# Relative position rows of 192 columns: each half of the queries gets its own columns

## The chip, the cores and the metric

The kernel runs on the 8 cores of one Trainium2 chip, two dies of four cores. The batch of 32 sequences is split, 4 per core, and the cores exchange nothing. The metric is the device time of the slowest core in microseconds (us). Each core has TensorE (PE; its weight loads are listed as PEld), VectorE (DVE), ScalarE (ACT), GpSimd (POOL) and SyncE (SP), which issues nearly all DMAs here.

## What is computed

Two layers of a small gated transformer over x of (32, 128, 256): cross attention to a context, attention with ragged widths, a decayed sum over the context, and attention with relative positions followed by a layer of 32 experts (top 4, evaluated densely here). The change lies in the attention with relative positions, 16 heads of 16 features, 128 queries and keys:

```python
pos = jnp.arange(Ss - 1, -Ss, -1, dtype=src.dtype)
p = (pe @ wp).reshape(2 * Ss - 1, H, HD)
ac = jnp.einsum('bihd,bjhd->bhij', q, k)
bd_full = jnp.einsum('bihd,phd->bhip', q, p)
rel = jnp.arange(Ss)[:, None] - jnp.arange(Ss)[None, :] + (Ss - 1)
bd = bd_full[:, :, jnp.arange(Ss)[:, None], rel]
att = jax.nn.softmax((ac + bd) * scale, axis=-1)
```

Of the 255 relative positions a query i only needs 128 neighbouring ones, and each query's window starts one further than that of the query before. Queries 0 to 63 together need 191 positions, and so do queries 64 to 127.

## The kernel before, in words

Work is cut into steps: one step is one layer for one of the core's 4 sequences, in the order cross (4 steps), ragged (4), relative (4). A step's heads are handled in units of four heads; a relative step has 4 units. The order of the work on each engine is not written by hand: `timetable()` simulates the stages with a table of durations, priorities and banks, and each engine then issues its stages in that fixed order. An engine never takes a later stage before an earlier one. The expert weights are staged by DMA, scaled and split into two f16 parts (L583, L661, L668, L1033) beside the attention. The experts of the first two sequences (L898 and L919, with DVE's L1266 and L1279) begin while the last two sequences are still in attention; the experts of all sequences then run to the end.

The relative positions go this way, for each unit u of a sequence b:

- `rel_products` (L778 to L791), twice per unit: TensorE multiplies the queries of two heads with the table of 256 positions (255 and one of padding) in f16 terms that are split for accuracy. Each product has 64 rows in the array, 128 queries as stationary columns and 256 moving columns. Both heads fill one PSUM bank, `bF`, 512 columns wide. The bank is used by every step of this kind, so the next one waits for the copy.
- `rel_copy` (L992 on ScalarE) copies the bank into half of `relrow[u]`, a row of 4 heads by 256 f32 for each query. There are four such row buffers; two are `rel_rows` and two lie in `cross_weights`, whose weights are no longer needed by then. The traces name the copies by either.
- `store_rel` (L589, issued by SP) stores the unit's rows, 512 KB, to `rel_scratch` in DRAM.
- `load_shifted` (L599, SP) waits for that store and loads 128 of the 256 columns of each row, with a row step one element short, so that each query's window starts one column earlier than that of the query before. It writes `rel_shifted` (`bd`), 256 KB. SP issues in order: while it waits for a store, nothing behind it is issued.
- `scores` (L813, TensorE) makes the content scores from the same `qk_stack`, `add_shifted` (L1190, VectorE) adds them onto `bd` once the load has landed, L1197 takes the maxima, L1001 (ScalarE) the exponentials, L824 the transposes, L836 the products with v.

In all: 32 product steps (64 products), 32 copies, 16 stores, 16 loads, 16 additions.

Of the kernel before, what the change touches and what calls it, by code (L numbers as in the profile page):

```python
# [18 lines left out]
F32, F16 = mybir.dt.float32, mybir.dt.float16  # L19
ACT = mybir.ActivationFunctionType  # L20
# [5 lines left out]
B, S, D = 32 // CORES, 128, 256  # L26
# [7 lines left out]
RELP = 256  # L34
TERMS = 4
STAGES = 4
STACKS = 2
PICKS = 4
RELS = 4
# [98 lines left out]
    return max((j for j in range(k) if bank(j, *i) == bank(k, *i)), default=-1)  # L138


HASTE = [-6000, 0, 2000, 1000, -6000, 0, 6000, -6000, 3000, 1000, 2000, 4000]

EXPERTS = ("hidden", "hid_high", "hid_low", "outputs", "added")
# [32 lines left out]
def timetable():  # L176
# [158 lines left out]

    urgency = {key: way[key] + (0 if key[0] in EXPERTS + WEIGHTS else HASTE[key[1]]) + STAGE_HASTE.get(key[0], 0) for key in stages}
    moved = 16500
# [81 lines left out]
def build(nc, a, out):  # L419
    with ExitStack() as ctx:  # L420
        def sb(name, shape, dt=F32):
            return ctx.enter_context(nc.sbuf_tensor(name, shape, dt))

        def sem(name):
            return ctx.enter_context(nc.semaphore(name))
# [21 lines left out]
        pos_parts, pos = sb("pos_parts", [P, 2, KT * RELP], F16), sb("pos_stack", [P, GROUPS, KT, RELP], F16)  # L447
# [14 lines left out]
        own, own_bias = sb("own_rows", [P, 2, 2]), sb("own_bias", [P, 2, 2, KT])  # L462
        parts, stack = sb("qk_parts", [P, 2, 2, 2, KT * S], F16), sb("qk_stack", [P, STACKS, 2, GROUPS, KT, S], F16)
        pr, prT = sb("probs", [P, 2, 4, S]), sb("probsT", [P, 2, 4, S])
        nmax = sb("neg_max", [P, 2, 4])
        rel_new, bd = sb("rel_rows", [P, 2, 4, RELP]), sb("rel_shifted", [P, 4, 4, S])

        rel_old = weights[CROSS][:].rearrange("p w k d -> p (w k d)").rearrange("p (u h r) -> p u h r", u=2, h=4)
        relrow = [rel_new[:, 0], rel_new[:, 1], rel_old[:, 0], rel_old[:, 1]]
# [28 lines left out]
        bF, psD, psF = banks[REL_BANK], banks[4][:, 0:D], banks[4]  # L498
# [13 lines left out]
            return psum[:, score_banks(k)[i % len(score_banks(k))], i // len(score_banks(k)) * S:(i // len(score_banks(k)) + 1) * S]  # L512

        pos_scratch = nc.dram_tensor("pos_scratch", (P, TERMS, KT * RELP), F16, kind="Internal")
        rel_scratch = nc.dram_tensor("rel_scratch", (B, 4, S, 4, RELP), F32, kind="Internal")


        x_loaded, ctxT_loaded, ctx_loaded = sems("x_loaded", 2), sems("ctxT_loaded", 2), sem("ctx_loaded")
# [14 lines left out]
        rel_done, rel_copied = sem("rel_done"), sem("rel_copied")  # L533
        rel_summed = sem("rel_summed")
        rel_stored, rel_loaded = sems("rel_stored", 4), sems("rel_loaded", 4)
# [11 lines left out]
        rows_of = lambda w: w.rearrange("(k p) n -> p k n", p=P)  # L547
        spread = lambda vec: vec.rearrange("(o n) -> o n", o=1)
        tv = a["ctxT"].rearrange("b (k p) s -> p b k s", p=P)

        with nc.Block() as block:
            @block.sync
            def _(sp):
# [32 lines left out]
                def store_rel(n, u):  # L586
                    b = batch(n)
                    sp.wait_ge(rel_copied, 8 * b + 2 * u + 2)
                    sp.dma_start(rel_scratch[b, u], relrow[u % RELS]).then_inc(rel_stored[u], 16)  # L589

                def load_shifted(n, u):

                    b = batch(n)
                    sp.wait_ge(rel_stored[u], 16 * (b + 1))

                    if b:
                        sp.wait_ge(probs_ready, unit_index(step(RELATIVE, b - 1), u) + 1)
                    src = bass.AP(rel_scratch, (b * 4 + u) * 4 * S * RELP + S - 1, [[4 * RELP - 1, S], [RELP, 4], [1, S]])
                    sp.dma_start(bd[:, u], src).then_inc(rel_loaded[u], 16)  # L599

                def store_positions():
                    sp.wait_ge(pos_split, 1)
# [96 lines left out]
            def _(pe):  # L699
# [74 lines left out]
                def half(p):  # L774

                    return slice(p * (P // 2), (p + 1) * (P // 2))

                def rel_products(n, h):  # L778

                    j = 8 * (batch(n)) + h  # L780
                    if j == 0:
                        pe.wait_ge(pos_loaded, 16)
                    b = batch(n)
                    if h < 2:
                        pe.wait_ge(stack_filled, PICKS * b + h + 1)
                    if j == 0:
                        pe.wait_ge(probs_ready, FIRST_STACK)
                    wait(pe, rel_copied, j)
                    for i, (r, t, p, head) in enumerate(members(n, h // 2)[2 * (h % 2):2 * (h % 2) + 2]):
                        ins = nc.tensor.matmul(bF[:, i * RELP:(i + 1) * RELP], stack[half(p), b % STACKS, 0, r, t, :], pos[half(p), r, t, :], start=True, stop=True)  # L790
                    ins.then_inc(rel_done, 1)  # L791

                def scores(n, u):
# [137 lines left out]
            def _(act):  # L931
# [52 lines left out]
                def rel_copy(n, h):  # L984
                    b, u, i = batch(n), h // 2, h % 2
                    act.wait_ge(rel_done, 8 * b + h + 1)

                    if b:
                        act.wait_ge(rel_stored[u], 16 * b)
                    elif u >= 2:  # L990
                        act.wait_ge(o_done, step(CROSS, B - 1) + 1)
                    nc.scalar.activation(relrow[u % RELS][:, 2 * i:2 * i + 2, :], bF.rearrange("p (h r) -> p h r", h=2), ACT.Copy).then_inc(rel_copied, 1)  # L992

                def exps(n, u):
                    k, b = unit_index(n, u), batch(n)
# [67 lines left out]
            def _(dve):  # L1063
# [122 lines left out]
                def add_shifted(n, u):  # L1186
                    k, b = unit_index(n, u), batch(n)
                    dve.wait_ge(scores_done, k + 1)
                    dve.wait_ge(rel_loaded[u], 16 * (b + 1))
                    nc.vector.tensor_tensor(bd[:, u], banks[score_banks(k)[0]].rearrange("p (h s) -> p h s", h=4), bd[:, u], ALU.add).then_inc(rel_summed, 1)  # L1190

                def maxima(n, u):
# [154 lines left out]
```

## Time and profile before

| | before |
|---|---|
| median of 3 runs | 275.28 us (274.01 to 275.68) |
| the profiled execution's own time | 275.6 us |
| its span (slowest core, core 4) | 273.8 us |
| spans of the 8 cores | 266.5 to 273.8 us |
| busy: PE / DVE / ACT / POOL | 238.3 / 212.2 / 153.1 / 109.9 us |
| L790, the 64 products with the positions | 12.7 us busy |
| L992, the 32 copies | 19.0 us busy |

Busy time is the time in which an engine has an instruction in flight; matmuls are pipelined, so a busy PE may be waiting for the end of one. The span of a core runs from its first to its last instruction. Times in the rows are us from the start of the core's span. The kernel's time is that of the slowest core. The relative steps lie between about 109 and 185 us.

### The profile page before, as it was taken

Reading aid. Unit: us, or ns where it says so; the run is one execution under the profiler, and the core shown is the slowest. Engines: PE = TensorE matmul, PEld = TensorE weight load, DVE = VectorE, ACT = ScalarE, POOL = GpSimd, SP = SyncE. Lnnn points to the kernel's source line nnn. Section 1 sums busy time; section 2 is a strip of 40 time slices with the busy share of each in tenths; the row PEclk is TensorE's granted clock in tenths of the full one; section 3 lists DMA queues with packets and bytes.
Section 4 is the critical chain, followed back from the end, with each engine's and each line's share of the span. In section 5 each row is a group of like instructions: output and inputs, shape, how many; then the busy total and the mean of one; then the engine's idle time right before and its main releaser. Section 6 shows DMA issues by size and latency. Waiting matters only on the chain.

```text
span 273.8 us, 6188 instructions; the slowest of 8 cores (266.5 to 273.8 us)
## 1 busy us (share of the span) xinstructions
PE 238.3 (87%) x2008; PEld 184.5 (67%) x2008; DVE 212.2 (78%) x562; ACT 153.1 (56%) x535; POOL 109.9 (40%) x156
## 2 busy tenths in 40 slices
PE   0578999997979867979869879999999999999993
PEld 0556876775767656645545746778787789888882
DVE  1267558788898986878876556897998999988886
ACT  2055569797648737779988587572641151221210
POOL 4037699999988996797620010000000200000000
PEclk9999999999989989999995699999999999999999
DMA  7999656530513222576664055544000001000001
GB/s 121 298 241 280 206 116 178 145 79 23 134 43 114 73 82 78 160 218 206 156 219 152 12 192 147 168 151 143 12 2 4 0 2 41 0 0 4 2 0 38
DMA packets 29214, 29.01 MB, mean 106 GB/s; under 512 B 2176, under 2 KB 25984, under 8 KB 29056
## 3 DMA queue, kind: packets, MB, share of 16 engines
q1 hardware_dynamic: 28752, 28.55, 36.4%
q8 instruction: 17, 0.28, 0.4%
q14 instruction: 13, 0.11, 0.2%
q10 hardware_dynamic: 432, 0.08, 0.1%
HBM read 19.18 MB, written 9.44 MB: 105 GB/s over the span
## 4 chain that ended last, share of the span: by engine, by line
PE 46%; DVE 17%; issue 10%; ACT 10%; POOL 8%; DMA 6%; DVEq 0%; SPq 0%; ACTq 0%
PE bank L898 12%; PE bank L919 11%; PE bank L724 7%; ACT probs L1001 5%; PE bank L806 3%; DVE t L1279 3%; PE bank L824 3%; DMA ctxT<-in_ctxT 3%; DMA rel_shifted<-rel_scratch 2%; POOL keys_lo L668 2%; PE bank L836 2%; DVE q_own L1266 2%; DVE probsT L1208 1%; POOL vals_staged L661 1%; DMA rel_scratch<-rel_rows 1%
## 5 line engine op out<-in xcount | busy, mean ns | idle before, releaser
L1279 DVE SCALAR_TENSOR_TENSOR t<-bank,gate,t 128x256 f32<-128x256 f32 x124 | 52.5, 476 | 4.8 <-PE bank L919 4.6
L1053 ACT ACTIVATE q_own<-bank 128x512 f16<-128x512 f32 x32 | 19.0, 595 | 54.7 <-PE bank L919 33.4
L919 PE MATMUL bank<-vals_hi,q_own 128*128 128x256 f16 x256 | 47.7, 273 | 0.4 <-DVE q_own L1266 0.3
L638 POOL TENSOR_TENSOR var<-mean_var,eps 128x1 f32<-128x1 f32 x28 | 6.7, 238 | 97.4 <-DVE mean_var L1098 97.2
L1001 ACT ACTIVATE probs<-bank,neg_max 128x128 f32<-128x128 f32 x96 | 33.7, 364 | 19.5 <-DVE neg_max L1202 18.5
L919 PE MATMUL bank<-vals_lo,q_own 128*128 128x256 f16 x128 | 34.9, 273 | 0.0
L824 PE MATMUL bank<-shape_constants,probs 128*128 128x128 f32 x160 | 26.4, 290 | 4.3 <-DVE probsT L1208 2.3
L1001 ACT ACTIVATE probs<-rel_shifted,neg_max 128x128 f32<-128x128 f32 x64 | 24.8, 393 | 6.4 <-DVE neg_max L1197 6.4
L919 PEld LDWEIGHTS bank<-vals_hi,q_own 128*128 128x128 f16 x256 | 25.1, 98 | 4.0 <-DVE q_own L1266 0.6
L898 PE MATMUL bank<-x2T_hi,keys_hi 128*128 128x256 f16 x128 | 24.4, 272 | 1.3 <-DVE q_own L1266 1.3
L824 PEld LDWEIGHTS bank<-shape_constants,probs 128*128 128x128 f32 x160 | 19.0, 148 | 9.6 <-issue 4.3
L1208 DVE COPY probsT<-bank 128x512 f32<-128x512 f32 x28 | 19.1, 683 | 7.4 <-PE bank L824 6.5
L898 PE MATMUL bank<-x2T_hi,keys_lo 128*128 128x256 f16 x128 | 24.4, 273 | 0.0
L898 PE MATMUL bank<-x2T_lo,keys_hi 128*128 128x256 f16 x128 | 24.4, 272 | 0.0
L1266 DVE SCALAR_TENSOR_TENSOR q_own<-bank,q_own 128x512 f16<-128x512 f32 x32 | 21.9, 683 | 2.4 <-ACT q_own L1053 2.2
L1202 DVE TENSOR_REDUCE neg_max<-bank 128x4 f32<-128x512 f32 x24 | 16.4, 687 | 9.2 <-PE bank L806 8.9
L806 PE MATMUL bank<-k_all,q_own 32*128 32x128 f32 (+1 forms) x192 | 17.0, 326 | 3.7 <-DVE k_all L1176 3.7
L836 PE MATMUL bank<-probsT,v 128*32 128x128 f32 x320 | 20.0, 285 | 0.3 <-DVE probsT L1208 0.2
L1001 ACT ACTIVATION_READ_ACCUMULATOR probs<-bank,neg_max 128x1 f32 x96 | 19.5, 203 | 0.0
L806 PEld LDWEIGHTS bank<-k_all,q_own 32*128 32x128 f32 (+1 forms) x192 | 12.6, 209 | 8.8 <-issue 6.2
L640 POOL TENSOR_TENSOR rstd<-var,minushalf 128x1 f32<-128x1 f32 x28 | 15.9, 568 | 2.2
L668 POOL TENSOR_TENSOR keys_lo<-keys_staged,keys_hi 128x512 f16<-128x512 f32 x12 | 14.4, 1203 | 2.1 <-ACT keys_hi L1033 2.1
(142 smaller groups left out, 532.1 us busy)
## 6 DMA issues: line engine op xcount, KB each, us to landing
rel_scratch<-rel_rows SPq DMA_DIRECT2D x8, 512.0 KB, 4.0
rel_shifted<-rel_scratch SPq DMA_DIRECT2D x16, 256.0 KB, 3.9
rel_scratch<-cross_weights SPq DMA_DIRECT2D x8, 512.0 KB, 4.0
keys_staged<-in_keys SPq DMA_DIRECT2D x24, 128.0 KB, 3.0
vals_staged<-in_values SPq DMA_DIRECT2D x12, 256.0 KB, 4.2
cross_weights<-in_cross_weights SPq DMA_DIRECT2D x2, 512.0 KB, 8.4
ragged_weights<-in_ragged_weights SPq DMA_DIRECT2D x1, 1024.0 KB, 15.4
relative_weights<-in_relative_weights SPq DMA_DIRECT2D x2, 512.0 KB, 6.4
```

The lines of the kernel that those rows point to most:

```text
L668: nc.gpsimd.tensor_tensor(lo, scaled_w, hi, ALU.subtract).then_inc(lo_split, 1)
L724: ins = nc.tensor.matmul(ps[:, t, :], w[:, k, t * P:(t + 1) * P], src[:, k, :], start=(k == 0), stop=(k == KT - 1))
L806: ins = nc.tensor.matmul(score_part(k, i), q_own[rows, n % 2, p, t, :], k_all[rows, n % 2, t, :], start=True, stop=True)
L824: ins = nc.tensor.transpose(banks[pT_bank(k)][:, i * S:(i + 1) * S], pr[:, k % 2, i, :], m["ident"])
L836: ins = nc.tensor.matmul(psY[32 * r:32 * r + 32, t, :], v[:, b, side, t * P + 32 * r:t * P + 32 * r + 32], prT[:, k % 2, i, :], start=(sid ...
L898: ins = nc.tensor.matmul(banks[hidden_bank(q)][:, j * width:(j + 1) * width], keys[kp][:, k, CHUNK * c + j, :], x2p[xp][:, k, group * widt ...
L919: ins = nc.tensor.matmul(banks[bank][:, t * D:(t + 1) * D], hT[q % 2][hp][:, j * width + t * P:j * width + (t + 1) * P], vals[vp][:, e, :] ...
L1001: ins = nc.scalar.activation(pr[:, k % 2, i, :], own_scores, ACT.Exp, bias=nmax[:, k % 2, i:i + 1], accum_out=sums[:, b, h:h + 1])
L1053: nc.scalar.activation(hT[q % 2][0][:], banks[hidden_bank(q)], ACT.Relu).then_inc(h_hi, 1)
L1208: nc.vector.tensor_copy(prT[:, k % 2], banks[pT_bank(k)].rearrange("p (h s) -> p h s", h=4)).then_inc(pT_copied_dve, 1)
L1266: nc.vector.scalar_tensor_tensor(hT[q % 2][1][:], banks[hidden_bank(q)], 0.0, hT[q % 2][0][:], ALU.max, ALU.subtract).then_inc(h_ready, 1)
L1279: nc.vector.scalar_tensor_tensor(acc[:, b], part, own, acc[:, b], ALU.mult, ALU.add).then_inc(y_added, 1)
```

## The change

The rows have 192 columns (`SEEN = RELP - S // 2`) instead of 256. Queries 0 to 63 use table columns 64 to 255, queries 64 to 127 use columns 0 to 191. Each of TensorE's products becomes two, each with 64 stationary columns (its half of the queries, which also is its half of the output partitions) and 192 moving columns. The copy takes 384 columns instead of 512, the store 384 KB instead of 512 KB. The load moves as many bytes as before, but in two DMAs of 64 partitions each, since the two halves start at the same column again; VectorE's addition waits for both on one semaphore. The row buffers in SBUF keep their place and size, and only their first 768 columns are used. The table of durations and `timetable()` are untouched, so the order of stages on every engine is the same.

```diff
+SEEN = RELP - S // 2
...
-        rel_scratch = nc.dram_tensor("rel_scratch", (B, 4, S, 4, RELP), F32, kind="Internal")
+        rel_scratch = nc.dram_tensor("rel_scratch", (B, 4, S, 4, SEEN), F32, kind="Internal")
...
+        def rel_rows(u):
+
+            return relrow[u % RELS].rearrange("p h r -> p (h r)")[:, 0:4 * SEEN]
...
-                    sp.dma_start(rel_scratch[b, u], relrow[u % RELS]).then_inc(rel_stored[u], 16)
+                    sp.dma_start(rel_scratch[b, u].rearrange("s h r -> s (h r)"), rel_rows(u)).then_inc(rel_stored[u], 16)
...
-                    src = bass.AP(rel_scratch, (b * 4 + u) * 4 * S * RELP + S - 1, [[4 * RELP - 1, S], [RELP, 4], [1, S]])
-                    sp.dma_start(bd[:, u], src).then_inc(rel_loaded[u], 16)
+                    row = 4 * SEEN
+                    for late in range(2):
+                        own = slice(late * S // 2, (late + 1) * S // 2)
+                        src = bass.AP(rel_scratch, ((b * 4 + u) * S + late * S // 2) * row + S // 2 - 1, [[row - 1, S // 2], [SEEN, 4], [1, S]])
+                        sp.dma_start(bd[own, u], src).then_inc(rel_loaded[u], 16)
...
-                        ins = nc.tensor.matmul(bF[:, i * RELP:(i + 1) * RELP], stack[half(p), b % STACKS, 0, r, t, :], pos[half(p), r, t, :], start=True, stop=True)
+                        for late in range(2):
+                            own, first = slice(late * S // 2, (late + 1) * S // 2), (1 - late) * S // 2
+                            ins = nc.tensor.matmul(bF[own, i * SEEN:(i + 1) * SEEN], stack[half(p), b % STACKS, 0, r, t, own], pos[half(p), r, t, first:first + SEEN], start=True, stop=True)
...
-                    nc.scalar.activation(relrow[u % RELS][:, 2 * i:2 * i + 2, :], bF.rearrange("p (h r) -> p h r", h=2), ACT.Copy).then_inc(rel_copied, 1)
+                    nc.scalar.activation(rel_rows(u)[:, 2 * i * SEEN:2 * (i + 1) * SEEN], bF[:, 0:2 * SEEN], ACT.Copy).then_inc(rel_copied, 1)
...
-                    dve.wait_ge(rel_loaded[u], 16 * (b + 1))
+                    dve.wait_ge(rel_loaded[u], 32 * (b + 1))
```

TensorE's rows at one place, from the second unit of the first relative sequence on. The products with the positions are L790 before; L813 (L823 after) are the content scores, L763 (L771) the selection of the f16 terms, L751 and L851 (L759 and L861) projections. Before:

```order
L763 MATMUL bank<-qk_parts,ctxT 128x256 x8
L790 MATMUL bank<-pos_stack,qk_stack 128x256 x2
L813 MATMUL bank<-qk_stack 128x128 x4
L751 MATMUL bank<-relative_weights,xnT 128x256 x2
L790 MATMUL bank<-pos_stack,qk_stack 128x256 x2
L813 MATMUL bank<-qk_stack 128x128 x4
L851 MATMUL bank<-ragged_weights,yT 128x256 x2
```

and after the change, where the products with the positions are L800:

```order
L771 MATMUL bank<-qk_parts,ctxT 128x256 x8
L800 MATMUL bank<-pos_stack,qk_stack 64x192 x4
L823 MATMUL bank<-qk_stack 128x128 x4
L759 MATMUL bank<-relative_weights,xnT 128x256 x2
L800 MATMUL bank<-pos_stack,qk_stack 64x192 x4
L823 MATMUL bank<-qk_stack 128x128 x4
L861 MATMUL bank<-ragged_weights,yT 128x256 x2
```

Nothing changed its place; each step issues four narrower products where it issued two. Over the whole program such a step stands right beside the content scores at ten boundaries, as twice here. SP's rows at the start of the relative positions (after the last staged weights), before:

```order
L589 DMA rel_scratch<-rel_rows 128x1024 x2
L599 DMA rel_shifted<-rel_scratch 128x4x128 x2
L589 DMA rel_scratch<-cross_weights 128x1024 x2
L599 DMA rel_shifted<-rel_scratch 128x4x128
L589 DMA rel_scratch<-rel_rows 128x1024
```

and after:

```order
L594 DMA rel_scratch<-rel_rows 128x768 x2
L607 DMA rel_shifted<-rel_scratch 64x4x128 x4
L594 DMA rel_scratch<-cross_weights 128x768 x2
L607 DMA rel_shifted<-rel_scratch 64x4x128 x2
L594 DMA rel_scratch<-rel_rows 128x768
```

The stores and loads keep their order; each load is two issues.

## Rows read from the trace of the kernel before

**Rows 1.** Spans and mean granted TensorE clock of the cores.

```profile
core 0: 269.4 us, clock 0.981
...
core 4: 273.8 us, clock 0.969
...
core 7: 272.3 us, clock 0.981
```

**Rows 2.** Chain of waits, cores 0, 4 and 7: start, us, what.

```profile
113.67 1.30 POOL keys_lo L668
...
176.19 1.45 PE bank L898 x12
...
114.77 1.30 POOL keys_lo L668
...
180.44 1.45 PE bank L898 x12
...
116.47 1.30 POOL keys_lo L668
...
179.13 1.45 PE bank L898 x12
```

**Rows 3.** Busy by stretch, core 4: PE, PEld, DVE, ACT, POOL, PEclk, DMA share, GB/s.

```profile
120.00:130.00 10.00, 9.37 (x72) 5.39 (x69) 8.39 (x20) 9.79 (x30) 8.49 (x11) 1.00 0.66 214
...
150.00:160.00 10.00, 8.64 (x62) 6.81 (x61) 5.39 (x19) 6.58 (x24) 0.00 (x0) 0.75 0.21 76
...
200.00:210.00 10.00, 9.82 (x107) 7.94 (x108) 8.57 (x21) 4.07 (x13) 0.00 (x0) 1.00 0.00 0
```

**Rows 4.** Chain of waits, core 4, in the relative steps.

```profile
121.30 0.49 ACT cross_weights L992
...
130.62 0.49 ACT rel_rows L992
131.12 3.98 DMA rel_scratch<-rel_rows
135.12 5.18 DMA rel_shifted<-rel_scratch
...
165.51 0.34 PE bank L790 x2
...
179.52 0.49 ACT cross_weights L992
```

**Rows 5.** Groups by form, core 4, 108 to 200 us: busy, mean ns, idle before.

```profile
L992 ACT ACTIVATE cross_weights<-bank 128x512 f32<-128x512 f32 x16 | 9.5, 594 | 1.0 <-PE bank L790 1.0
...
L1017 ACT ACTIVATE rT<-bank 128x256 f32<-128x256 f32 x3 | 1.1, 375 | 0.2
```

**Rows 6.** Timeline of TensorE, core 4: start, us, line, tile, form, count.

```profile
130.87 2.02 PE L724 MATMUL bank<-xnT,relative_weights 128*128 128x128 f32 x16 [0.33 <-ACT xnT L952]
...
173.29 0.39 PE L790 MATMUL bank<-pos_stack,qk_stack 64*128 64x256 f16 x2
173.51 0.38 PE L813 MATMUL bank<-qk_stack 64*128 64x128 f16 x4
...
175.43 0.43 PE L836 MATMUL bank<-probsT,v 128*32 128x128 f32 x8
...
183.14 0.39 PE L790 MATMUL bank<-pos_stack,qk_stack 64*128 64x256 f16 x2
183.50 0.38 PE L898 MATMUL bank<-x2T_hi,keys_hi 128*128 128x256 f16 x2
```

**Rows 7.** DMA issues of the page: tensor, queue, count, KB each, median us to landing.

```profile
rel_scratch<-rel_rows SPq DMA_DIRECT2D x8, 512.0 KB, 4.0
rel_shifted<-rel_scratch SPq DMA_DIRECT2D x16, 256.0 KB, 3.9
...
keys_staged<-in_keys SPq DMA_DIRECT2D x24, 128.0 KB, 3.0
```

**Rows 8.** Line L599, core 4: issue time in ns; and who waited, cores 4, 5.

```profile
L599 SPq DMA_DIRECT2D rel_shifted<-rel_scratch x16: 359/371/985, 117.4 to 189.6; - x16
...
  DVE rel_shifted L1190: 2.9, 3
...
  DVE rel_shifted L1190: 4.4, 3
```

## The prediction

> **What bounds the kernel now.** I read the cores first, then the chain of waits of several cores, then the engines by stretch.
>
> The spans differ by core, and the time is that of core 4 [rows 1]. On every core the chain passes the same two pieces: a split of weights on POOL, early in the relative steps (L668), and the first block of hidden products (L898) of the chain near 180 us [rows 2]. From that block to the end of the span it is 269.4 - 176.19 = 93.2 us on core 0, 273.8 - 180.44 = 93.4 on core 4, 272.3 - 179.13 = 93.2 on core 7 [rows 1, 2]. So the expert stage is a fixed tail: PE is busy 9.82 of 10 us there [rows 3]. What is gained before 180 us comes out at the end one for one, and nothing can be gained later, since the change touches nothing there. Between the two pieces core 0 takes 62.5 us, core 7 62.7, core 4 65.7 [rows 2]. Core 4's extra 3 us are a stall and what follows from it: its chain waits 3.98 us for a store and 5.18 for the load behind it [rows 4], and afterwards TensorE's granted clock is 0.75 in 150 to 160 us, thus at its lower level (1.2 GHz) half the time [rows 3].
>
> In the relative steps no single engine is the bound. In 120 to 130 us ScalarE is, with 9.79 of 10 us busy beside PE's 9.37 [rows 3], and the chain runs along its stages: core 4 has eight full pieces of L992, the copies that the change shortens, six of them from 121.30 to 130.62, one of the last at 179.52 [rows 4]. The pieces of L790 on it are five, each 0.3 to 0.5 us, one of them at 165.51 [rows 4].
>
> **The copies.** A copy of 512 f32 columns takes 0.594 us, one of 256 columns of the same types 0.375 [rows 5]; so 128 columns are (0.594 - 0.375) / 2 = 0.11 us. There are 32 copies: 3.5 us of ScalarE's time in all. What counts is the eight on core 4's chain: **-0.9 us**. The other 24 hide behind other work; if PE or VectorE took less there, some of them would count too, so -3.5 is the far end.
>
> **TensorE's products.** Two products of 256 columns stream in 0.22 us when the next instruction uses the same shape of tile (L790 at 173.29, L813 at 173.51) [rows 6]: 0.11 us for 256 columns, 0.08 for 192. A step has four of these now. The two halves of the queries lie in different columns of the array. If they stream beside each other, a step is 2 x 0.08 = 0.16 us, 0.06 less than now; if one after the other, 0.33, 0.11 more. The trace has no tile of 64 by 64, but the products with v (L836) use four column tiles of 32: eight records, four heads, in 0.43 us, where 16 records of as many columns over the whole array (L724) take 2.02, so that eight would be 1.0 [rows 6]. Column tiles do stream beside each other, with different moving data. I take 0.06 less.
>
> Against this stands a change of tile shape. After L790 the next product starts at 0.22 us where it has the same 64*128 tile, and at 0.36 where it has not (L790 at 183.14, L898 at 183.50) [rows 6]. So a change of shape costs 0.14 us. Before, the scores have the shape of the products with the positions; now they have another one, and at ten boundaries a drain comes in. On core 4's chain one of the five L790 pieces is such a place (165.51). Sum on the chain: 5 x -0.06 + 0.14 = **-0.2 us**; bounds: 5 x -0.06 = -0.3, and, with halves one after the other, 5 x 0.11 + 0.14 = +0.7. Over all 32 steps the two effects nearly cancel (-1.9 and +1.4), so hidden PE work is not relieved. The Trainium skill (TensorEngine Tiling (Array Packing), Key Properties) states that changing the tiling mode drains TensorE, while tiles of one mode run independently. By that rule, without the second half of the statement, the change would only cost; the rows show both halves, and the sum holds either way.
>
> The 64 extra products and weight loads are issued between long ones: eight pairs of L836 fit into 0.43 us [rows 6], so four pairs in a step are no issue bound.
>
> **The DMAs.** On core 4 one store and one load lie on the chain, 3.98 and 5.18 us [rows 4]. The store goes from 512 to 384 KB. Bounds: no change, or in proportion to its bytes, 3.98 / 4 = -1.0. A load of 256 KB lands after 3.9 us and one of 128 KB of keys after 3.0 [rows 7], 0.9 for 128 KB; but the stores of 512 KB take only 4.0, so bytes matter less in large rows. I take -0.3, nearer to no change. The load: the second DMA is issued 0.37 us after the first [rows 8], and moves the second half. Bounds: both halves land as a 128 KB load does, 0.37 + 3.0 = 3.4, thus 1.8 less than 5.18; or each half takes as long as the whole and the second queues behind the first, about 2 us more (rival B). I take +0.2, since the bytes and the 512-byte pieces are as before and only the late issue is new. Together **-0.1 us**, between -2.8 and +2.
>
> SP issues 16 DMAs more, 16 x 0.37 = 5.9 us. They sit behind a wait for a store, and what is queued behind is the next store, 0.37 us later, and behind that the copy on ScalarE that needs its row buffer again, one sequence later. That is hidden as long as the loads are early: VectorE waited for a load only three times, 2.9 us in all on core 4 and 4.4 on core 5 [rows 8]; the other 13 of 16 had landed. If that cover goes, each late load costs up to 0.4 us. VectorE's wait is now for two DMAs; behind it stand the maxima, then ScalarE's exponentials.
>
> **Sum.** -0.9 - 0.2 - 0.1 = -1.2 us against the profiled execution's 275.6 (span 273.8 and 1.8 around it): 274.4. The median of the runs is 0.3 lower, so I forecast **274.1 us**, 0.4% less. About 1% (2.75 us) is what a measurement of this kernel can tell from no change; below 272.5 I call it faster, above 278.0 slower.
>
> **Rivals.**
>
> *A, the stall goes.* Less DMA traffic and an earlier store let core 4's load land before VectorE wants it; then TensorE never idles long enough to lose its clock at 150 us, and core 4 passes the stretch in 62.7 us as core 7 does. For it: core 7 has the same program and no such wait. Then core 7 is the slowest: 272.3 - 0.9 - 0.2 = 271.2, plus 1.8: 273.0 us; with more hidden copies counting (half of the far end, 1.75 instead of 0.9) 272.2. Against it: the load needs to come 1 us or more earlier, and nothing but the store's quarter does that. Chance 0.22, from 271.4 to 273.
>
> *B, the halves land later; slower.* Place: L607 to L1190 in the first two relative sequences, where three loads are late already. If each of two half loads takes as long as the whole, and the second queues behind the first, a load lands later by its issue and about a half of 3.9 us, some 2 us. Three exposed waits then cost up to 6 us. With half of it, 1 us each: 275.3 - 1.1 (copies and products) + 3.0 = 277.2; with all of it 280. It decides from 0.4 us per load (1.1 / 3). For it: cores 4 and 5 already wait, and one loss of the clock costs 3 us more. Against it: keys in the same 512-byte pieces land in 3.0 us per 128 KB although two of these follow each other [rows 7]. Chance 0.18. The Trainium skill (DMA: Bandwidth & Descriptors, The descriptor swizzle) ties the partitions 0 to 63 and 64 to 127 to different ports; by it each half load would use only half of the ports, which speaks for B; no row has a load of 64 partitions.
>
> *C, halves of products in turn.* The column tiles do not overlap, or each drains: +0.7 on the chain instead of -0.2, in all 275.3 - 0.9 + 0.7 - 0.1 = 275.0 us. Chance 0.10.
>
> The forecast has 0.50, from 273 to 275.5.
>
> **Range and chances.** From 271.4 (A's low end) to 277.2 (B with half its price) it holds the forecast, A, C and half of B, some 0.85 before my own errors; the bounds of the DMA term lie inside. Faster by over 1%: 0.2 of A and 0.06 of the forecast's low tail, 0.26. Slower by over 1%: most of B's upper half and little else, 0.13. Within 1%: 0.61.
>
> **What would show it.** In the profile after: L1002's copies of 384 columns at about 0.48 us; a step of L800 with its successor of another shape 0.30 us after its start, and L823 not sooner than 0.28 behind an L800; stores at 3.0 to 3.8 us to landing; VectorE's waits for rel_shifted near 3 to 4.4 us on cores 4 and 5 (near zero under A, above 6 under B); the tail from the block of L898 to the end still 93.2 us on each core; the two pieces of rows 2 about 61.5 us apart on undisturbed cores. The prediction is wrong if copies off the chain come onto it, or if losses of TensorE's clock come or go on the slowest core, each worth 3 us.

## The result: 1.0% slower

The changed kernel takes 276.78 us (median of 13 runs, 275.33 to 278.58), the kernel before in the same session 275.41 (13 runs, 273.45 to 288.41). The ratio is 1.0096, with a 95% interval from 1.0071 to 1.0120. (Left out of every ratio are single runs in which the cores of one die are slowed as a whole, and runs over 1.5% above the fastest of the same kernel, so a ratio is not that of the two medians.) The forecast was 274.1 us, 0.4% less than before. The time lies at the upper end of the range, and its sign is wrong.

The profiled execution took 275.42 us. Its cores, to be read beside [rows 1]:

```profile
core 0: 269.0 us, clock 0.981
core 1: 271.6 us, clock 0.962
...
core 4: 273.5 us, clock 0.969
core 5: 273.6 us, clock 0.963
...
core 7: 269.6 us, clock 0.981
```

The slowest core takes nearly what it took, 273.6 us instead of 273.8. But the mean clock of four cores is now 0.962 or 0.963 and of two 0.969, where the kernel before had 0.969 on one core and 0.975 or more on the others. One profiled execution each doesn't tell the 1%; the runs do. They also list a mean clock for every core: in the 12 runs of the changed kernel that its ratio rests on, 75 of the 96 core means are 0.969 or lower, and they average 0.969; in 28 runs of the kernel before, made beside run 1 below, 8 of 224 are that low, and they average 0.983. What differs in the traces is this.

**The changed operations came out as costed.** The copies by form, core 5, 108 to 200 us (busy, mean ns, idle before); then the DMA issues of the page; then the issue time of the load (min/median/max in ns) and who waited for it, core 5:

```profile
L1002 ACT ACTIVATE rel_rows<-bank 128x384 f32<-128x384 f32 x16 | 7.8, 488 | 3.0 <-PE bank L800 2.6
L1002 ACT ACTIVATE cross_weights<-bank 128x384 f32<-128x384 f32 x16 | 7.7, 484 | 0.9 <-PE bank L800 0.9
```

```profile
rel_shifted<-rel_scratch SPq DMA_DIRECT2D x32, 128.0 KB, 3.5
...
rel_scratch<-rel_rows SPq DMA_DIRECT2D x8, 384.0 KB, 4.1
rel_scratch<-cross_weights SPq DMA_DIRECT2D x8, 384.0 KB, 3.8
```

```profile
L607 SPq DMA_DIRECT2D rel_shifted<-rel_scratch x32: 573/589/1332, 117.4 to 190.0; - x32
...
  DVE rel_shifted L1200: 2.8, 2
```

A copy is 0.486 us instead of 0.594 [rows 5], 0.11 less. In this execution the store is no quicker than in [rows 7]. A half load takes SP 0.59 us to issue (the medians of the cores are 0.59 to 0.62), where the whole one took 0.37 [rows 8]; a load is thus 1.18 us of issue, not the 0.74 I had reckoned.

**TensorE's clock is what is new.** The timeline of TensorE, first of the kernel before on core 4 and then of the changed one on core 5, at the same place of the program (start, us; in brackets the idle time and who ended it):

```profile
117.96 0.39 PE L790 MATMUL bank<-pos_stack,qk_stack 64*128 64x256 f16 x2
119.58 1.03 PE L763 MATMUL bank<-qk_parts,ctxT 128*128 128x256 f16 x8 [1.23 <-DVE qk_parts L1183]
120.54 0.39 PE L790 MATMUL bank<-pos_stack,qk_stack 64*128 64x256 f16 x2
120.95 1.08 PE L763 MATMUL bank<-qk_parts,ctxT 128*128 128x256 f16 x8
```

```profile
117.12 0.35 PE L800 MATMUL bank<-pos_stack,qk_stack 64*64 64x192 f16 x4
119.13 1.03 PE L771 MATMUL bank<-qk_parts,ctxT 128*128 128x256 f16 x8 [1.66 <-DVE qk_parts L1193]
120.09 0.44 PE L800 MATMUL bank<-pos_stack,qk_stack 64*64 64x192 f16 x4
120.51 1.87 PE L771 MATMUL bank<-qk_parts,ctxT 128*128 128x256 f16 x8
```

TensorE waits there for a part of the queries that VectorE splits. It waited 1.23 us before and waits 1.66 now; one product group later, the same eight products take 1.87 us instead of 1.08. The granted clock by stretch, the changed kernel, core 5 and then core 0 (columns as in [rows 3]):

```profile
120.00:130.00 10.00, 10.00 (x47) 5.92 (x46) 5.33 (x14) 7.02 (x25) 5.49 (x6) 0.51 0.49 142
...
120.00:130.00 10.00, 9.37 (x83) 5.78 (x83) 8.43 (x23) 9.82 (x34) 8.52 (x11) 1.00 0.70 192
```

0.51 is the lower level, 1.2 GHz, nearly all the time. TensorE is busy for the whole stretch and does 47 products where core 0, at 2.4 GHz, does 83. Cores 1 to 5 have 0.51 to 0.56 there, core 6 0.66 (its drop begins earlier), core 7 0.83, core 0 1.00. The kernel before had 1.00 on all eight. Later on both kernels drop once more: in 140 to 160 us every core of the kernel before and all but core 7 of the changed one lose some of the clock.

**What it costs.** The two pieces of [rows 2] on the chain of cores 1, 5 and 7 of the changed kernel:

```profile
112.44 1.30 POOL keys_lo L676
...
178.43 1.47 PE bank L908 x12
...
114.31 1.30 POOL keys_lo L676
...
180.15 1.47 PE bank L908 x12
...
114.56 1.30 POOL keys_lo L676
...
176.27 1.47 PE bank L908 x12
```

Core 7 needs 61.7 us between them, 1.0 less than the 62.7 it took before; cores 1 and 5 need 66.0 and 65.8. Core 7 is at the lower level for a few microseconds only, once (0.83 in 120 to 130 us), as most cores were before, later on (0.83 in 140 to 150). So the one core with no more loss of clock than before gains what was forecast, and the two that lose it for ten microseconds take 4.2 us longer than it does. The tail behind is unchanged: on core 5, 273.6 - 180.15 = 93.4 us.

### The profile page after: what moved, and what is told of

It reads as the page before. It is cut to its first block, busy times and chain, and to the rows that moved or that the text cites. A ratio compares the mean times of both kernels' runs of the same rounds, so it can differ in the third digit from the quotient of the medians.

```text
span 273.6 us, 6332 instructions; the slowest of 8 cores (269.0 to 273.6 us)
## 1 busy us (share of the span) xinstructions
PE 237.0 (87%) x2072; PEld 182.8 (67%) x2072; DVE 214.4 (78%) x562; ACT 150.4 (55%) x535; POOL 109.4 (40%) x156
## 4 chain that ended last, share of the span: by engine, by line
PE 47%; DVE 21%; issue 11%; ACT 8%; POOL 7%; DMA 3%; DVEq 0%; SPq 0%; ACTq 0%
PE bank L908 12%; PE bank L929 11%; PE bank L732 5%; ACT probs L1011 5%; PE bank L834 4%; DMA ctxT<-in_ctxT 3%; DVE t L1289 3%; PE bank L846 2%; PE bank L759 2%; PE bank L771 2%; PE bank L816 2%; PE bank L861 2%; DVE neg_max L1212 2%; DVE rel_shifted L1200 2%; DVE probsT L1218 2%
## 5 line engine op out<-in xcount | busy, mean ns | idle before, releaser
L1011 ACT ACTIVATE probs<-bank,neg_max 128x128 f32<-128x128 f32 x96 | 33.7, 363 | 16.6 <-DVE neg_max L1212 15.6
L816 PE MATMUL bank<-k_all,q_own 32*128 32x128 f32 (+1 forms) x192 | 15.9, 298 | 3.0 <-DVE k_all L1186 3.0
L816 PEld LDWEIGHTS bank<-k_all,q_own 32*128 32x128 f32 (+1 forms) x192 | 11.7, 188 | 7.9 <-issue 5.4
L771 PE MATMUL bank<-qk_parts,ctxT 128*128 128x256 f16 x64 | 9.9, 289 | 6.0 <-DVE qk_parts L1193 3.9
```

The source lines that it names most:

```text
L816: ins = nc.tensor.matmul(score_part(k, i), q_own[rows, n % 2, p, t, :], k_all[rows, n % 2, t, :], start=True, stop=True)
L1011: ins = nc.scalar.activation(pr[:, k % 2, i, :], own_scores, ACT.Exp, bias=nmax[:, k % 2, i:i + 1], accum_out=sums[:, b, h:h + 1])
```

## The experiments

The theory after the result (**clock theory**): the shorter products leave TensorE idle longer ahead of 120 us, its clock falls there on nearly every core, and this costs more than the change gains. The rivals: the split load is late (rival B of the prediction); the shape of the tiles is at fault; the copies. Each run is compared with the kernel before on the same chip; "clock" below is the granted one in 120 to 130 us.

**1. The products as before, all else changed.**

```diff
-for late in range(2): ... matmul(bF[own, i*SEEN:(i+1)*SEEN], stack[..., own], pos[..., first:first + SEEN])
+matmul(bF[:, i*RELP:(i+1)*RELP], stack[..., :], pos[..., :])      # the copy then takes 192 of each 256 columns
```

> The change without its narrower products: two products of 128 queries by 256 columns a step as before, the copy taking 192 of each 256 columns, stores of 384 KB and split loads as in the change. Left out: queries 0 to 63 read the wrong window. Theory of the clock (the narrower products leave TensorE less busy before 120 us, and it runs 120 to 130 us at its lower level): granted clock 1.00 in 120 to 130 us on nearly all cores, 273.5 to 275.5 us, under the kernel before's 275.4. Theory of the loads (two issues of 0.59 us for one of 0.37, data later): still slower than before, 276 to 277.5 us.

Measured: 273.47 us, ratio 0.9969 [0.9944, 0.9994]. Clock 1.00 on seven cores, 0.86 on core 5; cores 0 and 7 drop a little earlier (0.83 in 110 to 120 us). The loss of time went with the products, and so did the long drops. Copies, stores and split loads together are a gain of 0.3%, whose interval ends just under 1.

**2. One load of 128 partitions, all else changed.**

```diff
-for late in range(2): sp.dma_start(bd[own, u], src of 64 rows)
+sp.dma_start(bd[:, u], src of 128 rows)
```

> The change with one load of 128 partitions per unit instead of two of 64. Left out: queries 64 to 127 are right, 0 to 63 read a wrong window. Theory of the loads: VectorE's waits for the rows fall from 0.2 to 4.1 us per core to under 1, and the time to 274 to 275 us. Theory of the clock: the waits fall but the clock in 120 to 130 us stays near 0.5 on most cores, 276 to 277.5 us.

Measured: 276.96 us, ratio 1.0088 [1.0055, 1.0121]. The whole loss is there without the split load, and the clock is low on all eight cores, as on core 5:

```profile
120.00:130.00 10.00, 9.94 (x46) 6.07 (x43) 5.21 (x15) 6.94 (x25) 5.37 (x8) 0.51 0.36 116
```

**3. Each product of the changed kernel issued twice.**

```diff
-for late in range(2):
+for late in (0, 1, 0, 1):
```

> The change with each pair of half products issued twice, same result: 256 products of 192 columns instead of 128, some 0.16 us more of TensorE per step (5 us in all). Theory of the clock: TensorE stays busy through 110 to 120 us, granted clock 1.00 in 120 to 130 us on most cores, and the time falls in spite of more work, to 273.5 to 275.5 us. Theory of the loads: no gain, 277 to 279 us, slower than the change by the extra work on the chain.

Measured: 273.69 us, ratio 0.9985 [0.9962, 1.0008], clock 1.00 on all cores, here on core 5:

```profile
120.00:130.00 10.00, 10.00 (x104) 7.11 (x102) 8.48 (x25) 9.72 (x37) 8.32 (x12) 1.00 0.66 198
```

More work for TensorE made the kernel 1.1% faster than the changed one. This is the strongest single witness for the clock: nothing else about the changed kernel is different.

**4. The kernel before with its products split by query halves, 256 columns each.**

```diff
-matmul(bF[:, i*RELP:(i+1)*RELP], stack[..., :], pos[...])
+for late in range(2): matmul(bF[own, i*RELP:(i+1)*RELP], stack[..., own], pos[...])
```

> The kernel before with each product split into halves of 64 queries, still 256 columns; copies, stores and loads as before; same result. A step's columns stream in the same 0.22 us if the halves run beside each other. If the shape of the tiles by itself costs the clock or the time (drains, fewer rows of the array at work): clock under 1.00 in 110 to 130 us and 276 to 278 us. If the fewer columns are the cause: clock 1.00 there and 275 to 276 us (drains at ten boundaries of 0.14 us, one or two on the chain).

Measured: 273.79 us, ratio 0.9985 [0.9962, 1.0008], clock 1.00. Small tiles alone don't bring the loss.

**5. The kernel before with split loads alone.**

```diff
-sp.dma_start(bd[:, u], src of 128 rows)
+for late in range(2): sp.dma_start(bd[own, u], src of 64 rows)
```

> The kernel before with only its loads split into two DMAs of 64 partitions, same result. Theory of the clock: nothing of the change's loss is here; the clock in 120 to 130 us stays 1.00 and the time within 0.3% of the kernel before, slower by up to 0.8 us where a late load is exposed. Theory of the loads: 1 to 3 us slower.

Measured: 275.93 us, ratio 1.0072 [1.0043, 1.0102]. This missed my expectation: beside the long rows of before, two loads cost 0.7%. Its profiled execution is one of the longer ones (279.2 us), so its spans say little; what it shows on core 1, the second slowest, is a wait of VectorE for these loads, five times, 5.9 us in all, and TensorE's wait behind it:

```profile
L602 SPq DMA_DIRECT2D rel_shifted<-rel_scratch x32: 573/591/973, 118.1 to 194.9; - x32
...
  DVE rel_shifted L1193: 5.9, 5
```

```profile
124.11 0.60 PE L816 MATMUL bank<-qk_stack 64*128 64x128 f16 x4 [1.84 <-DVE rel_shifted L1193]
```

```profile
120.00:130.00 10.00, 8.14 (x38) 4.51 (x37) 5.02 (x10) 6.99 (x24) 5.86 (x6) 0.69 0.62 169
```

The last line is the stretch from 120 to 130 us on the same core: its clock is 0.69, and core 0, which waits 1.61 us at the same place, has 0.86. Both waited only 1.24 us ahead of 120 us, as before; the clock fell behind the second wait, and L816 took 0.60 us on core 1, beside 0.39 on core 0. So in this execution late loads cost the clock on two cores, where my expectation had 1.00. The other six keep it.

So rival B's mechanism exists. It wasn't what slowed the changed kernel, where run 2 took it away and the time and the clock stayed as they were.

**6. The changed kernel with products of 128 queries and 192 columns.**

```diff
-for late in range(2): ... 64x64 tile
+matmul(bF[:, i*SEEN:(i+1)*SEEN], stack[..., :], pos[..., 0:SEEN])      # 64x128 tile
```

> The change with products of all 128 queries by 192 columns, two per step, so that the columns stream for the same 0.16 us as in the change but in 64*128 tiles. Left out: queries 0 to 63 get the columns of the others. If the shorter streaming is what costs the clock: granted clock near 0.5 in 120 to 130 us on most cores and 276 to 277.5 us, as the change. If it is the smaller tiles: clock 1.00 there and 273 to 274.5 us.

Measured: 273.75 us, ratio 0.9991 [0.9968, 1.0014]. Clock 0.83 on five cores, 0.88 on one, 1.00 on two (of these core 5 drops at 115 us instead): the clock falls on seven cores, but for a third of the time that it does in the changed kernel (0.83 is a sixth of the stretch lost, 0.51 nearly half). The streams are as short as in the changed kernel and the wait ahead of 120 us is even longer (1.71 us, against 1.65); only the tile is twice as large. Neither of the two expectations holds: with the short streams alone the kernel is not slower, and run 4 shows that the small tiles alone don't bring a drop. The long drop, and with it the 1%, came only where the products were both short and on small tiles, with nothing added to them.

**7. The changed kernel with twelve full products ahead of the wait.** They go into a free bank and nothing uses them.

```diff
 ins.then_inc(rel_done, 1)
+if j == 5:
+    for _ in range(12): matmul(banks[7][:, 0:S], picks[...], parts[...])      # 128x128 tile, 128 columns
```

> The change with 12 products of 128 by 128 by 128 f16 more, into a bank that is free and whose result nobody reads, right before TensorE's wait of 1.66 us at 117.5 us; same result. They take about 0.65 us of that wait. Theory of the clock: granted clock 1.00 in 120 to 130 us on nearly all cores, and with the shorter copies and steps 272.5 to 273.5 us, some 1.5 us under the kernel before. If the clock is lost for another reason than how little TensorE has to do there: 276 to 277.5 us, clock near 0.5.

Measured: 275.87 us over all runs, ratio 0.9978 [0.9936, 1.0019]; clock 1.00 on all cores. This ratio rests on five of twelve runs, since the fastest took only 271.45 us: beside one of 293.37 us, six of 275.77 to 277.89 are left out. With these six it would be about 1.005 (means of 275.2 and 273.9 us). So the run shows that the clock at 120 us is kept, and leaves open whether the time of the kernel before comes back; its median did not reach the 272.5 to 273.5 us that I expected. TensorE's timeline, core 4:

```profile
117.99 0.84 PE L804 MATMUL bank<-qk_parts,ctxT 128*128 128x128 f16 x12
119.70 1.03 PE L771 MATMUL bank<-qk_parts,ctxT 128*128 128x256 f16 x8 [0.87 <-DVE qk_parts L1196]
120.67 0.35 PE L800 MATMUL bank<-pos_stack,qk_stack 64*64 64x192 f16 x4
121.08 1.08 PE L771 MATMUL bank<-qk_parts,ctxT 128*128 128x256 f16 x8
```

The idle time of 1.66 us has become 0.84 us of idle work and 0.87 of waiting, and the second L771 is back at 1.08 us. The two pieces of [rows 2] on core 5:

```profile
112.70 1.30 POOL keys_lo L676
...
174.81 1.47 PE bank L911 x12
```

That is 62.1 us in the profiled execution, beside 62.5 to 62.9 on undisturbed cores before.

**8. Products twice in the first relative sequence only.**

```diff
-for late in range(2):
+for late in ((0, 1, 0, 1) if b == 0 else (0, 1)):
```

> The change with the half products issued twice in the first relative sequence only (8 steps of 32), same result. Theory of the clock: clock 1.00 in 120 to 130 us, and less extra work than with all steps twice (273.7 us): 272.8 to 273.7 us. Else 276.5 to 277.5 us.

Measured: 273.94 us, ratio 0.9991 [0.9968, 1.0015]; clock 1.00. That is a little above the expected 273.7, but eight steps of 32 suffice, so the place is the first sequence.

With the clock kept, the kernels of runs 3 and 8 stand at 0.9985 and 0.9991, not at the 0.996 that the sum promised. The next runs asked where the rest is.

**9. Run 7 with one load of 128 partitions** (the edits of runs 2 and 7 together).

> The changed kernel with the twelve full products between the sixth step and the wait (as in the run before with them), and with one load of 128 partitions instead of two of 64 (queries 64 to 127 so get a shifted window of the wrong 128 columns; the amount moved is the same). Theory: once TensorE's clock is kept at 120 us, what eats the change's gain is the loads' two issues; a kernel before with two loads lost 0.7%, so the ratio to the kernel before is 0.991 to 0.996, at least 0.3% below the 0.998 of the run with two loads. Rival: the two loads cost nothing beside a kept clock (the 0.7% was itself clock loss), and this run gives 0.996 to 1.000 like that run. The clock is 1.00 from 110 to 140 us in both.

Measured: 273.39 us, ratio 0.9946 [0.9911, 0.9982], clock 1.00. As the first theory has it, but the interval overlaps with that of run 7; with run 7's six further runs the distance would be larger.

**10. Rows stored apart, so that one load suffices.** The scratch rows get 64 columns more, and one store puts queries 0 to 63 64 columns further right.

```diff
-sp.dma_start(rel_scratch[b, u] ..., rel_rows(u))
+dst = bass.AP(rel_scratch, ..., [[64 * ROW - 64, 2], [ROW, 64], [1, 4 * SEEN]])
+sp.dma_start(dst, rel_rows(u))
```

> The changed kernel with the twelve full products, and with scratch rows of 832 columns: one store of 128 partitions puts queries 0 to 63 64 columns further right in their rows than queries 64 to 127 (a destination in two blocks of 64 rows), so that one load of 128 partitions reads all windows. The whole result is computed. Theory that the two loads' issues cost: the split is now on the store, whose issue stays one; ratio to the kernel before 0.991 to 0.997, the DVE waits for the shifted rows shorter than with two loads. Rival: the destination in two blocks makes the store's issue as long as the two loads' were (over 0.3 us more on SP), and the ratio is 0.997 to 1.000.

Measured: 352.65 us, ratio 1.281 [1.276, 1.286]. A complete miss. The chain of waits, core 0:

```profile
115.88 16.22 DMA rel_scratch<-rel_rows
133.08 17.44 DMA rel_scratch<-cross_weights
...
186.62 10.24 DMA rel_scratch<-rel_rows
```

**11. The same with the products twice in the first sequence instead of the twelve.**

> As the run with the rows stored apart and one load, but without the twelve full products: the products of the first relative sequence run twice instead (which alone gave 0.999). The whole result is computed. Theory that the two loads' issues cost: 0.992 to 0.998. Rival, that they cost nothing: 0.998 to 1.001. The clock is 1.00 from 110 to 140 us on at least six cores.

Measured: 352.96 us, 1.281: the same store, the same loss.

**12. Copies and stores alone** (run 1 with one load of 128 partitions).

> The kernel before with the short copies, the short rows in the scratch and the smaller store alone: products of 128 queries and 256 columns, one load of 128 partitions (the first 192 columns are kept, so the windows of queries 0 to 63 are not theirs). Theory: this shows the gain of copies and stores without any of the change's prices, about the 1.0 us of the prediction, ratio 0.993 to 0.997, and at least 0.1% below the 0.997 of the same kernel with two loads. Rival: the gain is already all in that kernel and the two loads cost nothing: 0.996 to 0.998.

Measured: 274.15 us, ratio 0.9964 [0.9930, 0.9998]. Core 1's two pieces are 62.55 us apart with a drop of the clock (0.91 in 120 to 130 us); core 5's, with none there:

```profile
112.56 1.30 POOL keys_lo L674
...
174.48 1.47 PE bank L904 x12
```

61.9 us, 0.6 to 1.0 less than before. The gain of copies and stores is there. It doesn't tell what the second load costs: run 1, which has it, is at 0.9969, and the two theories needed a distance of 0.1% at least.

**13. Rows stored apart by two stores of 64 partitions, one load; with the twelve products.**

```diff
+for late in range(2): sp.dma_start(dst of 64 rows, rel_rows(u)[late * 64:(late + 1) * 64])
```

> The changed kernel with the twelve full products, and with scratch rows of 832 columns as in the run with the store in two blocks, but the store as two transfers of 64 partitions each (192 KB each, issued one after the other), then one load of 128 partitions. The whole result is computed. Theory A, that a transfer's layout in memory is what the store in two blocks paid for, and not the split: each store lands in about 3 us as in the other runs, the pair costs one more issue on SP (0.2 to 0.7 us), and the ratio to the kernel before is 0.993 to 0.999. Rival B: the split costs the same on either side of the scratch, 0.997 to 1.000, like the 0.998 with two loads. Rival C: rows 64 columns longer than what is stored in them are themselves slow (the store took 10 to 18 us), and it is slow again, over 1.1.

Measured: 275.35 us, ratio 1.0013 [0.9979, 1.0046]. The issue times on SP, core 1:

```profile
L597 SPq DMA_DIRECT2D rel_scratch<-rel_rows x16: 445/543/583, 111.9 to 174.8; - x16
L607 SPq DMA_DIRECT2D rel_shifted<-rel_scratch x16: 365/366/777, 115.9 to 187.6; - x16
```

The rows of 832 columns are not slow in themselves, against rival C: the stores land in 2.8 and 2.9 us. The destination in two blocks was. The ratio lies above what either A or B expected (up to 0.999 and 1.000), so no gain of the split store over the split load shows; the 64-partition transfer costs SP 0.54 us here, too.

**14. Twelve small products instead of the full ones** (64x64 tile, 128 columns).

> The changed kernel with twelve products at the same place as in the run with twelve full products, of the same 128 columns, but on a quarter of the array (64 rows and 64 columns of it). Theory A, that the clock at 120 us depends on how much of the array TensorE's products fill and not only on how long it streams: the granted clock falls at 120 us on most cores as in the changed kernel, ratio 1.006 to 1.012. Theory B, that only the time in which TensorE streams counts: the clock stays at 1.00 from 110 to 140 us as with the full products, ratio 0.996 to 1.000.

Measured: 274.54 us, ratio 1.0007 [0.9975, 1.0039]. Clock 1.00 on six cores, 0.83 and 0.85 on two. Neither theory alone: products on a quarter of the array keep the clock on most cores, as theory B has it, but not on all. On core 2, one of the two:

```profile
116.97 0.83 PE L804 MATMUL bank<-qk_parts,ctxT 64*64 64x128 f16 x12
118.78 1.03 PE L771 MATMUL bank<-qk_parts,ctxT 128*128 128x256 f16 x8 [0.98 <-DVE qk_parts L1196]
```

**15. The kernel before with the same twelve full products.**

> The kernel before with the same twelve full products after the sixth step. It tells whether they gain anything by themselves. Theory: before keeps its clock there anyway, so that they cost their own 0.6 us at most, partly in the wait of 1.2 to 1.7 us that follows; ratio 0.999 to 1.003, and the changed kernel's gain with them (0.998) is then its own. Rival: they spare the kernel before its own later drop near 150 us (0.75 on the profiled core), ratio 0.993 to 0.998, and the changed kernel has no gain of its own beside that.

Measured: 274.41 us, ratio 0.9988 [0.9958, 1.0018]. They neither gain nor cost anything there that can be told from zero. The changed kernel with them (run 7) is not told from the kernel before with them.

**What they say together.** TensorE's wait ahead of the products with the context (L763, L771) near 119 us, from the timelines of the cores, and how many cores drop to the lower level near it, both in the profiled execution; then the mean of the clocks of all cores over all the runs that the ratio rests on:

| kernel | wait, us | cores with a drop | mean clock | ratio |
|---|---|---|---|---|
| before | 1.24 (one core 1.40) | none | 0.983 | 1 |
| 4, small tiles, 256 columns | 1.19 | none | 0.983 | 0.9985 |
| 3 and 8, products twice | 0.93 | none | 0.983, 0.983 | 0.9985, 0.9991 |
| 7, 9, 13, twelve full products | 0.87 | none | 0.983, 0.983, 0.983 | 0.9978, 0.9946, 1.0013 |
| 15, before with twelve full products | 0.46 | none | 0.980 | 0.9988 |
| 14, twelve small products | 0.98 | 2, short | 0.982 | 1.0007 |
| 5, before with split loads | 1.24 (one core 1.41) | 2, behind a later wait | 0.981 | 1.0072 |
| 1 and 12, products as before | 1.49 | 3 and 2, short | 0.981, 0.981 | 0.9969, 0.9964 |
| 6, 192 columns, large tiles | 1.71 | 7, short | 0.978 | 0.9991 |
| the change; 2, with one load | 1.65 | 6 long and 1 short; 8 long | 0.969, 0.968 | 1.0096, 1.0088 |

The two kernels that are 1% slower are the two with long drops, and they have the lowest clock over all runs, too. The wait by itself doesn't order the kernels: run 6 has the longest.

The wait grew in two parts: from 1.24 to 1.49 with the shorter copies (runs 1 and 12), and from there to 1.65 with the shorter products. VectorE's split, which ends it, does not come as much earlier. Both things that the change shortens are ahead of it, and turn into idle time of TensorE.

VectorE's waits for the shifted rows, in us, summed over the eight cores of each profiled execution, tell of the loads. With one load: before 10.1, run 4 5.7, run 15 10.8; runs 2, 9 and 12 (short rows) 2.6, 3.9 and 1.0. With two: the change 16.6, runs 1, 3, 6, 7, 8, 14: 5.7, 8.1, 18.7, 7.9, 10.4, 18.2; run 5 (long rows) 26.7. With two stores (run 13) 18.4. The short rows with one load relieve the waits, and a split in two, of either transfer, takes this back in whole or in part.

## Why the prediction was wrong

- **The copies** (-0.9 us on the chain): right. 0.486 us each, as forecast. The chain of core 4 has nine full copies from 121.30 to 179.52 us, not the eight that I counted; that is 0.1 us more. Run 12 shows copies and stores alone at 0.9964.
- **The products** (-0.2 us): right in their own time. A step with its successor of another shape takes 0.28 us (forecast 0.30), so the halves do stream beside each other, and rival C is out. Run 4, which has twice the tiles and none of the shorter streams, is no slower than before. On core 7 of the changed kernel the whole comes to -1.0 us, beside -1.1 by these two terms.
- **The step that failed** is the one that set TensorE's work off the chain at nothing: "hidden PE work is not relieved", and "The other 24 hide behind other work". I asked only whether the relieved time reaches the end, and not what the engine does with it. It idles, and in the changed kernel a wait of TensorE that has grown from 1.24 to 1.65 us is followed by ten microseconds at half its clock on six of eight cores, which cost 4.2 us on cores 1 and 5. The prediction did hold this as its last caveat ("if losses of TensorE's clock come or go on the slowest core, each worth 3 us"), but no rival had it, and so it had neither a place nor a chance. Only its good side was written out, as rival A. The price of 3 us, read from core 4, measured 4.2. Runs 3 and 8 show that it is the clock: each adds work to TensorE only, and each takes both the drop and the loss of time away; run 7 takes the drop away.
- **The base.** I also took the slowest core's own 3 us of lost clock at 150 us [rows 2, 3] as staying. In the changed kernel the loss at 120 us takes its place: 66.2 us between the pieces on core 4, where it was 65.7. That is why the two profiled executions are alike (275.4 and 275.6 us) while the medians are not: the early drop is there on seven of eight cores, while before only cores 4 and 5 lost more than one short piece of the clock (0.74 and 0.75, 0.83 and 0.83 in 140 to 160 us).
- **The DMAs** (-0.1 us): the load was mis-sized, and the store's -0.3 can't be judged from one execution. It landed after 4.1 and 3.8 us in the changed kernel's profile, no sooner than the 4.0 of before, but after 2.4 to 2.8 in the profiles of runs 1, 3, 7, 9 and 12 (the medians of the two buffers); what a DMA takes to land varies between executions by more than my term. The second load's issue was put at 0.37 us, the row of a 128-partition load; it is 0.59, and the first half's too, so that the pair is issued in 1.18 us instead of 0.37: +0.8 us, not +0.4. Whether this eats what is left of the gain is not shown: run 7 against run 9 gives 0.9978 and 0.9946, whose intervals overlap; run 1 against run 12 gives 0.9969 and 0.9964, the change against run 2 1.0096 and 1.0088, and both pairs lie closer still; and run 5's 0.7% is of the kernel with long rows.
- **Rival B** had the sign, and a mechanism that run 5 shows, but not the cause: run 2 has no split load and the whole loss. VectorE's waits on cores 4 and 5 were 3.3 and 2.8 us, about the band that I gave for the forecast (3 to 4.4). The Trainium skill (SBUF — State Buffer, "Can I just issue two DMAs to hit both halves?") says that two transfers on the two halves of the partitions run hardly faster than one. No run here measures two such transfers together against one. What the traces show points the same way: a half of 128 KB landed 2.9 to 3.0 us after its issue in runs 1, 3 and 7, a whole of 256 KB after 3.1 in runs 2 and 12. Half the bytes on half the partitions saved 0.1 to 0.2 us, and the second half starts 0.59 us behind the first.

**What stays open.** Why the drop is short in run 6 and three times as long in the changed kernel, with the longer wait in run 6; the rows show that it depends on the tiles, not how. The length of the wait alone is therefore not shown to be the cause: runs 3, 7 and 8 shorten it and add work to TensorE at once. And why core 0 of the changed kernel keeps its clock through the same wait of 1.64 us.

No kernel that computes everything beats the kernel before beyond doubt: the changed one with its products twice is at 0.9985 [0.9962, 1.0008], or 0.9991 [0.9968, 1.0015] where only the first sequence has them twice. Both are clearly faster than the change by itself.

## What to carry over

When an edit shortens work that feeds a wait of TensorE, look for the longest such waits in its timeline, and ask what the clock does if they grow: the price (here 4.2 us, where the wait grew by 0.4 us and the products around it were short and on small tiles) belongs into the sum as a rival of its own. A cheap test is to issue TensorE's shortened work twice and to read the granted clock; if it stays at 1.00 and the kernel gets faster, it was the clock. And a transfer split in two by partitions costs more than twice its issue on the queue (1.18 us instead of 0.37): ask who waits for that queue before splitting.

## What the runs showed of the hardware

- Products that nobody needs made a kernel faster, from a ratio of 1.0096 to 0.9985 (run 3), by keeping TensorE at 2.4 GHz.
- With the same wait of 1.64 to 1.66 us, the clock fell to 1.2 GHz near 120 us on seven cores of the changed kernel and stayed at 2.4 on one. On core 5 the L771 right behind the wait still took its 1.03 us, and the next one 1.87 instead of 1.08; on core 7 the first already took 1.27.
- Issuing a load into 64 partitions takes SP 0.59 to 0.62 us (medians of the cores, all runs with split loads), into 128 partitions 0.37, with the same row pieces of 512 bytes. For stores the medians are 0.48 to 0.55 us for 64 partitions (run 13) against 0.33 to 0.34 for 128 (before).
- A store of 384 KB whose destination is described in two blocks of 64 rows is issued in 0.49 us and keeps the chain waiting for 10 to 18 us, where the same bytes land after 2.4 to 4.1 us in one block, and each half after 2.8 or 2.9 in two transfers. Run 10 is 28% slower by it; what makes it slow stays open.
